# 1/root of three late LayerNorm chunks as a power on GpSimd, in place of ScalarE's root and VectorE's reciprocal

**Trace summary.** One profiled execution on the slowest core, in us unless ns is written; L12 is line 12 of the kernel. 1 busy time (PEld: TensorE's weight loads), 2 busy tenths in 40 slices (PEclk: granted clock), 3 DMA queues, 4 the chain that ended last, 5 costly groups with the idle time before them and its releaser, 6 DMA issues.

```text
span 419.0 us, 6055 instructions
## 1 busy us (share of the span) xinstructions
PE 403.2 (96%) x2023; PEld 320.2 (76%) x2023; DVE 346.3 (83%) x789; ACT 296.3 (71%) x545; POOL 88.2 (21%) x170
## 2 busy tenths in 40 slices
PE   8999999999999999999999999999988999999991
PEld 8999999987878889999998788877865665344561
DVE  2689998899978778688786677799996999898996
ACT  1566666778668666685766555863688999897597
POOL 2655010000000000000000000033774784000582
PEclk9999999999999999999999999999999999999998
DMA  6423110000100000000000000001101220000045
GB/s 194 148 102 100 52 42 11 2 0 2 50 0 2 0 1 2 0 2 1 0 2 0 2 1 0 2 1 50 52 6 55 92 77 26 0 0 0 25 179 201
DMA packets 9038, 15.48 MB, mean 37 GB/s; under 512 B 1200, under 2 KB 2736, under 8 KB 9008
## 3 DMA queue, kind: packets, MB, share of 16 engines
q1 hardware_dynamic: 7488, 12.41, 9.0%
q0 software_dynamic: 656, 2.10, 1.4%
q10 hardware_dynamic: 864, 0.59, 0.5%
HBM read 10.90 MB, written 4.19 MB: 36 GB/s over the span
## 4 chain that ended last, share of the span: by engine, by line
PE 72%; DVE 15%; ACT 8%; issue 3%; DMA 1%; ACTq 0%; DVEq 0%; POOL 0%; POOLq 0%
PE bank L561 9%; PE bank L563 9%; PE bank L562 9%; PE bank L573 5%; PE bank L976 5%; PE bank L575 5%; PE bank L574 5%; PE bank L337 3%; ACT normed L793 3%; PE bank L346 3%; PE bank L329 3%; DVE st L751 3%; PE bank L361 3%; PE bank L321 3%; PE bank L322 3%
## 5 line engine op out<-in xcount | busy, mean ns | idle before, releaser
L615 ACT ACTIVATE gate<-bank,gate_bias 128x512 f32<-128x512 f32 (+1 forms) x182 | 114.7, 668 | 50.4 <-PE bank L575 50.4
L561 PE MATMUL bank<-H_hi,w_hi 128*128 128x512 f32 (+1 forms) x182 | 71.0, 390 | 1.7 <-DVE res L1141 0.9
L563 PE MATMUL bank<-H_hi,w_lo 128*128 128x512 f32 (+1 forms) x182 | 70.5, 387 | 0.0
L562 PE MATMUL bank<-H_lo,w_hi 128*128 128x512 f32 (+1 forms) x182 | 70.5, 387 | 0.0
L885 POOL TENSOR_TENSOR h_sum<-H_hi,H_lo 128x512 f32<-128x512 f32 x16 | 21.6, 1352 | 225.0 <-DVE H_lo L679 217.7
L647 DVE TENSOR_TENSOR cell_in<-gate,gate 128x512 f32<-128x512 f32 (+1 forms) x32 | 21.5, 671 | 34.2 <-ACT gate L615 34.2
L573 PE MATMUL bank<-state_hi,w_hi 128*128 128x512 f32 (+1 forms) x128 | 49.0, 383 | 0.0
L575 PE MATMUL bank<-state_hi,w_lo 128*128 128x512 f32 (+1 forms) x128 | 48.8, 381 | 0.0
L574 PE MATMUL bank<-state_lo,w_hi 128*128 128x512 f32 (+1 forms) x128 | 48.7, 380 | 0.0
L621 ACT ACTIVATE cell_tanh<-cell 128x512 f32<-128x512 f32 (+1 forms) x50 | 30.6, 611 | 19.4 <-DVE cell L657 18.1
L393 ACT ACTIVATE p_gate<-bank,gate_bias 128x512 f32<-128x512 f32 x48 | 32.3, 689 | 15.1 <-PE bank L323 15.0
(11 more groups left out here) (124 smaller groups left out, 826.5 us busy)
## 6 DMA issues: line engine op xcount, KB each, us to landing
xr<-in_x_dram SPq DMA_DIRECT2D x16, 256.0 KB, 2.5
out_dram<-normed SPq DMA_DIRECT2D x15, 256.0 KB, 2.0
xs<-in_x_turned_dram SPq DMA_DIRECT2D x14, 256.0 KB, 2.5
w_nat<-in_Wih_dram POOLq DMA_DIRECT2D x4, 256.0 KB, 3.1
w_nat<-in_Whh_dram POOLq DMA_DIRECT2D x3, 256.0 KB, 3.1
xs<-in_x_turned_dram ACTq DMA_DIRECT2D x2, 128.0 KB, 3.4
xs<-in_x_turned_dram SPq DMA_DIRECT2D x2, 128.0 KB, 3.7
wg<-in_Wg_dram SPq DMA_DIRECT2D x2, 64.0 KB, 3.2
```

Of the source, the lines that this page charges most:

```text
L561: nc.tensor.matmul(ps, w_hi[p - 1][0][:, g, :], in_hi, start=True, stop=False)
L562: nc.tensor.matmul(ps, w_hi[p - 1][0][:, g, :], in_lo, start=False, stop=False)
L563: last = nc.tensor.matmul(ps, w_lo[p - 1][0][:, g, :], in_hi, start=False, stop=step == 0)
L615: nc.scalar.activation(gate[x][g][:, 0:n], gate_bank_of(x, g)[:, 0:n], FUNCS[g], bias=gate_bias[:, j:j + 1]).then_inc(gates_out[x], 1)
```

**Old kernel.**

- time, median of 3 runs: 421.03 us (420.97 to 421.08)
- the profiled execution: 421.02 us, span 419.0 us
- PE busy: 403.2 us, 96%
- DVE (VectorE) busy: 346.3 us, 83%
- ACT (ScalarE) busy: 296.3 us, 71%
- POOL (GpSimd) busy: 88.2 us, 21%
- chain that ended last: PE 72%, DVE 15%, ACT 8%

**Computes.**

```python
def _layernorm(x, axis=-1, eps=1e-05):
    m = jnp.mean(x, axis=axis, keepdims=True)
    v = jnp.var(x, axis=axis, keepdims=True)
    return (x - m) / jnp.sqrt(v + eps)
...
    x = _layernorm(x + _L0_gnn_ref(x, adj, ...), axis=-1)   # graph convolutions, LSTMs over windows
    x = _layernorm(x + _L1_gnn_ref(x, adj, ...), axis=-1)   # A_hat x, two linear layers with batch norm
    return x                                                # [64, 128, 128] float32
```

**Patch.** Chunks 12, 13 and 14 of the third pass (12 to 14 behind the 16 chunks of the first LayerNorm, hence 28 to 30) join the first four in `BY_POWER`. For them ScalarE issues no root and VectorE no reciprocal; GpSimd adds eps to the variance and raises the sum to the power -0.5, just before the chunk's shift row. VectorE's normalisation and the shift row of these chunks wait for the power. Counts of semaphores are adapted, and names with `early_` become names with `power_`.

```diff
+        BY_POWER = [*range(EARLY), *range(2 * CHUNKS - 4, 2 * CHUNKS - 1)]
...
+        def rooted_before(n):
+
+            return sum(m not in BY_POWER for m in range(n + 1))
...
         def ln_rstd(dve, n, k):
-            dve.wait_ge(root_out, n + 1 - EARLY)
+            dve.wait_ge(root_out, rooted_before(n))
             nc.vector.reciprocal(rstd[k][:, :, 0], root[k][:, :, 0]).then_inc(rstd_out, 1)
 
-        def early_rstd(pool, n, k):
+        def rstd_by_power(pool, n, k):
             pool.wait_ge(var_out, n + 1)
-            nc.gpsimd.tensor_scalar(early_var[k][:, :], mean_var[k][:, :, 1], EPS, None, ALU.add).then_inc(early_var_out, 1)
-            pool.wait_ge(early_var_out, n + 1)
-            nc.gpsimd.tensor_tensor(rstd[k][:, :, 0], early_var[k][:, :], minus_half[:, :], ALU.pow).then_inc(early_rstd_out, 1)
+            nc.gpsimd.tensor_scalar(power_var[k][:, :], mean_var[k][:, :, 1], EPS, None, ALU.add).then_inc(power_var_out, 1)
+            pool.wait_ge(power_var_out, n + 1 - rooted_before(n))
+            nc.gpsimd.tensor_tensor(rstd[k][:, :, 0], power_var[k][:, :], minus_half[:, :], ALU.pow).then_inc(power_rstd_out, 1)
+
+        def wait_rstd(engine, n):
+            if n in BY_POWER:
+                engine.wait_ge(power_rstd_out, n + 1 - rooted_before(n))
+            else:
+                engine.wait_ge(rstd_out, rooted_before(n))
...
-            if n < EARLY:
-                pool.wait_ge(early_rstd_out, n + 1)
-            else:
-                pool.wait_ge(rstd_out, n + 1 - EARLY)
+            wait_rstd(pool, n)
             nc.gpsimd.tensor_tensor(shift_row[k][:, :, 0], neg_mean[k][:, :, 0], rstd[k][:, :, 0], ALU.mult).then_inc(shift_out, 1)
...
                 c = at_chunk(j, END_DVE)
                 if c is not None:
+                    if CHUNKS + c in BY_POWER:
+                        wait_ended(pool, c - RING)
+                        rstd_by_power(pool, CHUNKS + c, c % RING)
                     ln_shift(pool, CHUNKS + c, c % RING)
...
                 c = at_chunk(j, START)
-                if c is not None:
+                if c is not None and CHUNKS + c not in BY_POWER:
                     ln_root(act, CHUNKS + c, c % RING)
...
-                if end is not None:
+                if end is not None and CHUNKS + end not in BY_POWER:
                     ln_rstd(dve, CHUNKS + end, end % RING)
...
-                    dve.wait_ge(rstd_out, CHUNKS + end + 1 - EARLY)
+                    wait_rstd(dve, CHUNKS + end)
```

More of the change, by code:

```diff
@@ L193, in build @@
         minus_half = whole.tile("minus_half", [128, NB])
-        early_var = [whole.tile(f"early_var{k}", [128, NB]) for k in range(RING)]
+        power_var = [whole.tile(f"power_var{k}", [128, NB]) for k in range(RING)]
         bst = [whole.tile(f"bst{n}", [128, 6 * CHUNKS + (3, 3, 9)[n]]) for n in range(3)]
@@ L226, in build @@
         hsum_out, hT_made, res_out = sem("hsum_out"), sem("hT_made"), sem("res_out")
-        half_made, early_var_out, early_rstd_out = sem("half_made"), sem("early_var_out"), sem("early_rstd_out")
+        half_made, power_var_out, power_rstd_out = sem("half_made"), sem("power_var_out"), sem("power_rstd_out")
         st_out, var_out, root_out, rstd_out, neg_out, shift_out, part_a, part_b = (
@@ L912, in pool_gnn2 @@
                         sum_of_halves(EARLY + ahead)
-                early_rstd(pool, c, c % RING)
+                rstd_by_power(pool, c, c % RING)
                 normalise(c)
```

**Effect.** The kernel needs nearly the same time, 0.49% more.

The changed kernel takes 423.61 us (median of 22 runs, 422.23 to 424.66), the kernel before 421.14 us, measured beside it (22 runs, 420.93 to 423.11). The ratio is 1.0049, with a 95% interval of 1.0038 to 1.0061: slower. The prediction was 422.2 us, within 421.6 to 422.6.

The account below looks back on a forecast made before the run. ScalarE held the chain of waits at the end, with VectorE as full; the power would make GpSimd the slowest link. The base of 421.03 plus 1.16 us of lateness gave 422.2 us, range 421.6 to 422.6.

Parts of the forecast that it names:

- the slowest link: Last pass, chunks 12 to 14: the power on in-order GpSimd, 1.95 us per chunk against VectorE's 1.3 to 1.6.
- GpSimd's turn: GpSimd's work per chunk: 0.31 us addition to power, 1.04 power, about 0.08 behind, 0.32 to shift row, 0.20 row: 1.95.
- the forecast 1.16: Lateness in us at VectorE's normalisation of chunk 14, 415.55 instead of 414.39, handed on to ScalarE's last normalisation.
- the base: Time of the kernel before, 421.03 us, to which the predicted delay was added.
- VectorE's wait: VectorE waits for powers, losing about 0.35 us at chunk 12; chunk 15's reciprocal, shift row and last normalisation follow 1.16 later.
- The rival: Last pass: a power done before VectorE needs it gives three roots back, about 420.5 us; chance of faster 0.07.

**Why the direction was right and the time too low.**

**What the change does.** It makes the last pass, measured from the reciprocal of chunk 11 to the end of the last normalisation, 1.56 us longer, and the cause is the length of the power in GpSimd's in-order queue. A power of 128x4 takes 1.04 us there, and with the addition ahead of it and the negated mean and shift row behind it one chunk takes GpSimd 2.04 us, while in the kernel before VectorE brings a chunk every 1.2 to 1.6 us (its aggregations start 1.24, 1.58 and 1.47 us apart). With a product of 0.20 us in the power's place, which leaves out 1/root, and every other instruction and wait as in the change, the pass was back at 6.60 us, against 6.71 before and 8.27 with the change.

**Right: which engine becomes the slowest link.** The prediction named GpSimd's queue and let the lateness add up over the three chunks to the last normalisation. The trace has GpSimd alone in the chain from 411.90 to 418.26 us, and the shift rows come 0.83 us late for chunk 12 and 1.90 us late for chunk 14. With the power for chunk 14 alone the pass was 0.29 us longer in its trace; three in a row made it 1.56 us longer, not three times 0.29. The times of that kernel are less clear: 0.5 us above the kernel before, which is near a third of 1.56, so a fixed price for each power is not ruled out by them.

**Mis-sized: GpSimd's turn.** The prediction added up 1.95 us per chunk, with nothing between a shift row and the next addition, and let the first addition start when the first of GpSimd's instructions for chunk 12 had started in the kernel before. Measured are 2.04 to 2.05 per turn, with 0.28 us from the start of one shift row to the next addition (413.97 to 414.25) in place of the row's 0.20. The first addition also came 0.09 us later than assumed (0.63 us behind the reciprocal of chunk 11, against 0.54). That delay and two turns, each 0.09 us or a little more, together with 0.05 more from the power's end to VectorE's start (0.10 instead of 0.05) and 0.07 in the last steps, make the 0.40 us by which 1.56 exceeds the forecast 1.16. It puts the median of the shorter group at 422.68 us, just above the range, where 422.2 was forecast; the other 0.09 us is the base, 421.03 from three runs against 421.12. The time that was missing lies between instructions, where the added waits are; which of them takes it, if any, was not tried.

**Left out: the start.** The prediction put no term at the start of the execution; the three runs that it had, 420.97 to 421.08 us, all belonged to the shorter group. Half of the 22 runs of the changed kernel, and 5 of the 22 of the kernel before, have the longer time; where such a run was traced, TensorE worked at about half its pace for two more groups of eight products (2.08 and 1.92 us in place of 1.16 and 1.06), and the groups lie 1.8 us apart. The times of each kernel form two groups by it. It moves the median from 422.68, the median of the shorter group, to 423.61, which lies between the groups and is the time of no run: how far above the range the median came out hangs on the share of slow starts among these 22 runs. When the changed kernel was measured again, 3 of 12 runs were so, and 8 of 23 of the kernel before, with medians of 422.81 and 421.24 us. The start is thus not shown to be an effect of the change, and with 14 of 34 long runs against 18 of 80 over all sets it is not excluded; what decides it stays open.

**Only half of the path: VectorE's wait.** The prediction led the delay through VectorE, which waits 0.41 to 0.46 us for each power. That wait is real but not needed for the loss. With roots and reciprocals put back, and the powers made into a tile that nobody reads, VectorE did not wait for them and the kernel still took 422.88 us, against 421.27 of the kernel before, with a pass of 8.26 us. The shift rows stand behind the powers in the same queue, and ScalarE cannot end a chunk without its shift row. In the changed kernel, too, the chain goes from the shift row of chunk 14 (418.05) straight to ScalarE's last group (418.34); the reciprocal of chunk 15, through which the prediction led it, starts only at 418.40.

**The rival: too generous.** If the power were short, the prediction had said, three roots would be given back and the kernel would take about 420.5 us. With a product in its place it took 421.01 us against 421.27, an interval that includes no change (420.92 against 421.23 in the shorter group), and the pass became 0.11 us shorter. The prediction priced each root at 0.18 us; in the chain of the kernel before those of chunks 12 to 14 take 0.48, 0.18 and 0.52 (at 410.43, 412.31 and 413.20). Even so little came back, for once the roots had left ScalarE the chain went through VectorE, which is full there too: statistics, aggregation and normalisation of a chunk followed each other every 1.51 us without a reciprocal, against 1.58 and 1.51 with one (411.30, 412.88 and 414.39, where VectorE's normalisations of chunks 12 to 14 start in the kernel before). The reciprocals, priced at 0.1 us each, were mostly hidden.

**What to carry to other kernels.**

An engine with little work over the whole span can still be too slow for a place in a chain: compare the time that it needs for one turn, with everything that stands in its queue behind the new work, with the pace of the engine that feeds it. One late result in a pipeline may cost little; several in a row on an engine slower than the pace add up. Before removing work from the engine in the chain, look whether another one is as full, since that one sets what can be won.

**What the runs showed of the hardware.**

A power of 128x4 on GpSimd takes 1.04 us, a product or a sum of the same size 0.20 to 0.23, and where one instruction waits for the one before it, 0.08 us or more lie between them (an addition of 0.23 us is followed by its power 0.31 after its start). The Trainium skill, in GPSIMD Engine Reference, section 2.1, says that consecutive GpSimd instructions are no barrier between the engine's cores, and asks for a wait on the producer's semaphore where an instruction reads partitions that another core wrote just before. The kernel waits so between the addition and the power and between the negated mean and the shift row, and the trace shows 0.08 to 0.09 us at both; whether these waits are needed here no run shows. Another 0.09 us lies between the power and the negated mean, which does not read the power (412.52 + 1.04 to 413.65), so these gaps are not shown to be the price of a wait.

TensorE's first groups of eight products took 1.16 and 1.06 us in some executions and 2.08 and 1.92 in others of the same kind, with a granted clock of 1.00, 2.4 GHz, shown for both. The slow ones came behind a pause of 0.68 us, and also where that pause was filled with products but another of 0.53 us stood earlier; fast ones came behind pauses of 0.56 and of 1.22 us. The Trainium skill, in TensorE: Matmul & The Clock Gate, Part 1, says that matmuls at the start run at half the clock and that their number changes from run to run. The lengths here agree, at about 1.8 times; the granted clock of the profile does not show it.
